# First layer's experts: rows gathered through a list of tokens instead of scattered into sorted order

**Profile.** How to read it: one execution, slowest core, us unless ns; L and a number is a source line. 1 busy time by engine, 2 the same in 40 slices (tenths; PEclk the granted TensorE clock), 3 DMA queues, 4 the chain that set the end, 5 groups by cost and what they waited for, 6 DMA issues and landing times.

```text
span 3932.8 us, 47259 instructions
## 1 busy us (share of the span) xinstructions
PE 3583.7 (91%) x16340; PEld 2026.3 (52%) x16340; DVE 2517.5 (64%) x6414; ACT 1678.2 (43%) x3112; POOL 1144.0 (29%) x1174
## 2 busy tenths in 40 slices
PE   8899999888989999899859999999899999999998
PEld 6477877445445544555435555555543333433332
DVE  4533433655899988898754444443567887777784
ACT  3344233232433344334423333233236666666666
POOL 0611111421455555555512222222221111011111
PEclk8999999989999999999979999999899999999999
DMA  4356555213656666666610000000111111111100
GB/s 164 138 178 207 204 191 180 83 33 118 185 190 212 200 201 193 207 199 196 199 66 3 1 0 1 0 0 1 38 25 25 24 27 33 32 30 29 32 19 22
DMA packets 121759, 382.07 MB, mean 97 GB/s; under 512 B 28240, under 2 KB 56032, under 8 KB 111536
## 3 DMA queue, kind: packets, MB, share of 16 engines
q0 software_dynamic: 57328, 301.90, 24.1%
q1 hardware_dynamic: 63104, 75.05, 6.7%
q10 hardware_dynamic: 1088, 2.10, 0.1%
HBM read 322.32 MB, written 31.20 MB: 90 GB/s over the span
## 4 chain that ended last, share of the span: by engine, by line
PE 61%; DVE 24%; ACT 6%; issue 4%; POOL 4%; DMA 2%; POOLq 0%; ACTq 0%; SPq 0%; DVEq 0%
PE ps L184 46%; PE ps L2476 5%; DVE pm L2624 5%; PE ps L1963 3%; DVE gathB L1622 2%; PE ps L1445 2%; DVE mi L1564 2%; DVE hacc L1606 2%; DVE ps L2627 2%; ACT P L2757 2%; POOL xs_sorted L1160 1%; DVE mx L1560 1%; POOL gathA L1761 1%; DVE fa L1872 1%; DMA gathA<-in_tab,idx 1%
## 5 line engine op out<-in xcount | busy, mean ns | idle before, releaser
L2757 ACT ACTIVATE P<-ps 128x512 f32<-128x512 f32 (+3 forms) x1280 | 586.8, 546 | 212.1 <-PE ps L184 210.5
L2624 DVE TENSOR_REDUCE pm<-ps 128x1 f32<-128x512 f32 x768 | 484.2, 683 | 112.6 <-PE ps L184 112.5
L1761 POOL DMA_INDIRECT gathB<-in_tab,idx x256 | 283.1, 1106 | 371.9 <-PE ps L1445 301.7
L184 PE MATMUL ps<-QS,KS 49*128 49x512 f32 (+3 forms) x1280 | 333.1, 420 | 17.1 <-DVE pm L2624 13.2
L1761 POOL DMA_INDIRECT gathA<-in_tab,idx x256 | 274.8, 1073 | 225.2 <-DVE gte L1578 147.5
L184 PE MATMUL ps<-KS,QS 48*128 48x512 f32 (+3 forms) x1280 | 305.5, 425 | 15.8 <-DVE pm L2627 6.3
L2476 PE MATMUL ps<-P,Va 128*32 128x512 f32 (+3 forms) x2560 | 307.7, 553 | 5.7 <-POOL P L2814 2.7
L2814 POOL TENSOR_SCALAR_AFFINE_SELECT P<-P 128x256 f32<-128x256 f32 x256 | 103.7, 409 | 707.9 <-ACT P L2757 707.5
L184 PEld LDWEIGHTS ps<-QS,KS 49*128 49x128 f32 x1280 | 157.7, 188 | 225.2 <-DVE pm L2624 81.5
L184 PE MATMUL ps<-f,K 128*128 128x512 f32 x1024 | 253.3, 399 | 13.9 <-POOL f L2221 11.4
L2627 DVE CUSTOM_DVE_ANT_0 ps<-ps,past 128x128 f32<-128x128 f32 (+3 forms) x512 | 239.6, 514 | 26.6 <-PE ps L184 24.7
(11 more groups left out here) (359 smaller groups left out, 6954.5 us busy)
## 6 DMA issues: line engine op xcount, KB each, us to landing
xs_sorted<-zero SPq DMA_DIRECT2D x1, 9088.0 KB, 33.9
xs<-xs_sorted SPq DMA_DIRECT2D x71, 128.0 KB, 2.2
ys_sorted<-ys SPq DMA_DIRECT2D x71, 128.0 KB, 1.7
KS<-hi SPq DMA_DIRECT2D x256, 32.0 KB, 2.0
QS<-hi SPq DMA_DIRECT2D x256, 32.0 KB, 2.0
gathA<-in_tab,idx POOLq DMA_INDIRECT x256, 5.6
gathB<-in_tab,idx POOLq DMA_INDIRECT x256, 5.1
KS<-lo SPq DMA_DIRECT2D x128, 32.0 KB, 2.0
```

What stands on the lines that cost most here:

```text
L184: m = pe.matmul(out, w, x, start=start and i == 0, stop=stop and i == len(pairs) - 1, skip_group_check=True)
L1761: pool.indirect_dma_start(out=(GA, GB)[half][:, h, :], out_offset=None, in_=d[f"tab{half}"], in_offset=bass.IndirectOffsetOnAxis(ap=idx[t ...
L2624: v = dve.tensor_reduce(m, p, AX.X, ALU.max)
L2757: act.activation(P_[:, hh, off:BW], psx.tile("s2", j, n, kt, pr, hh)[:, off:BW], ACT.Exp).then_inc(*psx.emptied(MN.act, "s2", j, n, kt, pr ...
```

**Timings so far.**

- median of 3 runs: 3947.79 us (3941.51 to 3949.03)
- the profiled execution: its own time, its span: 3934.69 us, 3932.8 us
- TensorE (PE) busy: 3583.7 us, 91%
- VectorE (DVE) busy: 2517.5 us, 64%
- ScalarE (ACT) busy: 1678.2 us, 43%
- GpSimd (POOL) busy: 1144.0 us, 29%
- mean granted TensorE clock: 0.948

**Reference program.**

```python
def _L0_ffn_ref(x, Wr, W1, W2, W3):
    xf = x.reshape(-1, C)                       # 4096 x 256
    gate_logits = xf @ Wr                       # 8 experts
    w, idx = jax.lax.top_k(gate_logits, 2)
    w = jax.nn.softmax(w, axis=-1)
    comb = jnp.sum(w[:, :, None] * jax.nn.one_hot(idx, 8), axis=1)
    h = jnp.einsum('nc,ech->neh', xf, W1)       # hidden 384
    g = jnp.einsum('nc,ech->neh', xf, W3)
    y = jnp.einsum('neh,ehc->nec', jax.nn.silu(h) * g, W2)
    return jnp.einsum('nec,ne->nc', y, comb).reshape(B, T, C)
```

**Change tried.** The rows are not scattered. ScalarE's token-major copies of the 32 chunks are written to DRAM (`x_rows`) in token order by four transfers. For each of the 64 pairs of choice and chunk, a position is split into a tile (`phi`) and a place within it (`plo`). VectorE compares both with a row of counted numbers, which gives 0/1 marks; GpSimd multiplies the marks of the tile by the token's number; and 64 products with accumulation on TensorE, in 8 batches of 8, give a table of 128 x 71 token numbers (`tok`). GpSimd gathers each tile's rows by it, five tiles ahead. The zero fill, the scatters and the read-back go. The gate products go to four banks, one per 8 chunks, and VectorE finds maxima and their indices group by group. `BEFORE` becomes 12 (after 9 new steps), and the weight of an attention step 1.4. The expert buffers are now parts of one tile, so that the marks can share their memory. The diff, cut:

```diff
-            BEFORE, AFTER = 60, 20
+            BEFORE, AFTER = 12, 20
-                weave((attn, 1.8), (experts, 1.0))
+                weave((attn, 1.4), (experts, 1.0))
...
@@ sp @@
-                sp.dma_start(XS.rearrange("(i p) c -> p i c", p=128), zero[:, :, :].broadcast_to([128, TILES, 256])).then_inc(
-                    *ZERO.tick("zero"))
-                def sorted_in(i):
-                    sp.wait_ge(*FF.pe.has("xT", i - NXS))
-                    sp.dma_start(xs[i % NXS][:, :], XS[i * 128:(i + 1) * 128, :]).then_inc(*XSL[i % NXS].tick(i))
...
+                for k in range(4):
+                    c, e = 9 * k, min(9 * k + 9, NC)
+                    sp.wait_ge(*FF.act.has("rows", (e - 1) // 2 * 2))
+                    sp.dma_start(XR[c * 128:e * 128, :].rearrange("(c p) k -> p c k", p=128),
+                                 FW[k][:, 0:(e - c) * 256].rearrange("p (c k) -> p c k", k=256)).then_inc(*ROWS.tick(k))
@@ pe_route @@
-                gates = psf.fill("gate", keep=True)
-                pe.wait_all(psf.freed("gate"))
                 for c in range(0, NC, 2):
+                    if c % 8 == 0:
+                        gates = psa.fill("gate", c // 8)
+                        pe.wait_all(psa.freed("gate", c // 8))
...
@@ pe_moe, after the rank products @@
+                p = psf.fill("tok", keep=True)
+                pe.wait_all(psf.freed("tok"))
+                for b in range(2 * NC // HOT):
+                    pe.wait_ge(*FF.dve.has("marks", b))
+                    pe.wait_ge(*FF.pool.has("marks", b))
+                    for m in range(HOT):
+                        q = pe.matmul(p[:, 0:TILES], lo1[b % 2][:, m, :], hi1[b % 2][:, m, :], start=b == 0 and m == 0,
+                                      stop=b == 2 * NC // HOT - 1 and m == HOT - 1, skip_group_check=True)
+                    q.then_inc(*FF.pe.tick("marks", b))
+                    yield
+                psf.unkeep("tok")
                 yield from delay(BEFORE)
@@ dve_route @@
+                for g in range(NC // 8):
+                    cs = range(8 * g, 8 * g + 8)
+                    dve.wait_ge(*FF.pe.has("gate", g))
...
@@ dve_moe @@
                 dve_places(dve)
+                yield
+                for b in range(2 * NC // HOT):
+                    ms = slice(b * HOT, (b + 1) * HOT)
+                    dve.wait_ge(*FF.dve.has("plo"))
+                    dve.wait_ge(*FF.pe.has("marks", b - 2))
+                    dve.tensor_tensor(hi1[b % 2], iot[:, None, 0:TILES].broadcast_to([128, HOT, TILES]),
+                                      phi[:, ms, :].broadcast_to([128, HOT, TILES]), ALU.is_equal).then_inc(*FF.dve.tick("hi", b))
+                    dve.tensor_tensor(lo1[b % 2], iot[:, None, :].broadcast_to([128, HOT, 128]),
+                                      plo[:, ms, :].broadcast_to([128, HOT, 128]), ALU.is_equal).then_inc(*FF.dve.tick("marks", b))
+                    yield
+                dve.wait_ge(*FF.pe.has("marks", 2 * NC // HOT - 1))
+                dve.tensor_copy(tok[:, :], psf.tile("tok")[:, 0:TILES]).then_inc(*psf.emptied(FF.dve, "tok"))
                 yield from delay(BEFORE)
@@ pool_moe @@
-                for c in range(NC):
-                    for s in range(2):
-                        pool.indirect_dma_start(out=XS, out_offset=bass.IndirectOffsetOnAxis(ap=posu[:, s, c:c + 1], axis=0),
-                                                in_=xtok[c], in_offset=None, bounds_check=TILES * 128 - 1,
-                                                oob_is_err=False).then_inc(*SCAT.tick(c, s))
...
+                def rows(i):
+                    pool.wait_ge(*FF.pe.has("xT", i - NXS))
+                    pool.indirect_dma_start(out=xs[i % NXS], out_offset=None, in_=XR,
+                                            in_offset=bass.IndirectOffsetOnAxis(ap=tok[:, i:i + 1], axis=0),
+                                            bounds_check=T - 1, oob_is_err=False).then_inc(*XSL[i % NXS].tick(i))
+                for b in range(2 * NC // HOT):
+                    c = b * HOT % NC
+                    pool.wait_ge(*FF.dve.has("hi", b))
+                    pool.tensor_tensor(hi1[b % 2], hi1[b % 2], idt[:, c:c + HOT, :].broadcast_to([128, HOT, TILES]),
+                                       ALU.mult).then_inc(*FF.pool.tick("marks", b))
```

More of the change, by code:

```diff
@@ L423, in layer0, with part @@
             fidx = sb("fidx", [128, TILES], U32)
-            zero = sb("zero", [128, 1, 256])
+            plo, phi = (sb(n_, [128, 2 * NC, 1]) for n_ in ("plo", "phi"))
+            idi = sb("idi", [128, NC], I32)
+            idt = sb("idt", [128, NC, 1])
+            tok = sb("tok", [128, TILES], U32)
             FW = [sb(f"FW{i}", [128, 2304]) for i in range(4)]
[L427 to L431, removed]
+            moe_ = sb("moe", [128, 256 * (NXS + 2 + 3 + 3 + 3)])
+            def part(at, n):
+                return moe_[:, at:at + n]
+            xs = [part(i * 256, 256) for i in range(NXS)]
+            ys = [part((NXS + i) * 256, 256) for i in range(3)]
+            xsT = [part((NXS + 3 + i) * 256, 256).rearrange("p (a b) -> p a b", a=2) for i in range(2)]
+            sil, hT = ([part((NXS + 5 + k) * 256 + i * 384, 384).rearrange("p (a b) -> p a b", a=3) for i in range(2)] for k in (0, 3))
             ph.close()
@@ L437, in layer0 @@
             F2 = [f[:, 1536:2304].rearrange("p (k c) -> p k c", k=3) for f in FW]
-            XS = nc.dram_tensor("xs_sorted", (TILES * 128, 256), F32).ap()
+            XR = nc.dram_tensor("x_rows", (T, 256), F32).ap()
             YS = nc.dram_tensor("ys_sorted", (TILES * 128, 256), F32).ap()
+            HOT = 8
+            lo1, hi1 = ([part(at + i * HOT * n, HOT * n).rearrange("p (a b) -> p a b", a=HOT) for i in range(2)]
+                        for at, n in ((0, 128), (2 * HOT * 128, TILES)))
             qh, kh = [QK[:, i, :] for i in range(2)], [QK[:, 2 + i, :] for i in range(2)]
             cv, dv = ([t_[:, :].rearrange("p (c t) -> p c t", c=4) for t_ in ts] for ts in (exa, exb))
-            W0, ZERO, SCAT = load("w0"), load("zero"), load("scatter")
+            W0, ROWS = load("w0"), load("rows")
             XSL, FWL = [load(f"xs{i}") for i in range(NXS)], [load(f"fw{i}") for i in range(4)]
@@ L473, in sp @@
                 sp.dma_start(vec[:, :], d["vec0"]).then_inc(*W0.tick("vec0"))
-                sp.wait_ge(*FF.dve.has("zero"))
-                sp.dma_start(XS.rearrange("(i p) c -> p i c", p=128), zero[:, :, :].broadcast_to([128, TILES, 256])).then_inc(
-                    *ZERO.tick("zero"))
-                def sorted_in(i):
-                    sp.wait_ge(*FF.pe.has("xT", i - NXS))
-                    sp.dma_start(xs[i % NXS][:, :], XS[i * 128:(i + 1) * 128, :]).then_inc(*XSL[i % NXS].tick(i))
-                sp.wait_ge(*SCAT.total())
-                for i in range(NXS - 1):
-                    sorted_in(i)
+                for k in range(4):
[3 more added lines that the diff above has]
+                                 FW[k][:, 0:(e - c) * 256].rearrange("p (c k) -> p c k", k=256)).then_inc(*ROWS.tick(k))
                 for i in range(TILES):
-                    if i + NXS - 1 < TILES:
-                        sorted_in(i + NXS - 1)
                     sp.wait_ge(*FF.dve.has("y", i))
@@ L652, in pe_route @@
                     for i in range(2):
-                        m = chain(pe, gates[:, (c + i) * 8:(c + i + 1) * 8], [(tokens(c + i)[:, k, :], Wr[:, k, :]) for k in range(2)])
-                m.then_inc(*FF.pe.tick("gate"))
-                psf.unkeep("gate")
+                        m = chain(pe, gates[:, (c + i) % 8 * 8:((c + i) % 8 + 1) * 8],
+                                  [(tokens(c + i)[:, k, :], Wr[:, k, :]) for k in range(2)])
+                    if c % 8 == 6:
+                        m.then_inc(*FF.pe.tick("gate", c // 8))
             def pe_moe(pe):
@@ L865, in own @@
                     dve.wait_ge(*FF.dve.now())
[L867 to L870, removed]
-                for c in range(NC):
[L872 to L877, removed]
+                for g in range(NC // 8):
+                    cs = range(8 * g, 8 * g + 8)
+                    dve.wait_ge(*FF.pe.has("gate", g))
+                    dve.tensor_copy(lg[:, 8 * g:8 * g + 8, :].rearrange("p a b -> p (a b)"), psa.tile("gate", g)[:, 0:64]).then_inc(
+                        *psa.emptied(FF.dve, "gate", g))
+                    own()
+                    for c in cs:
+                        i = dve.max(m8[:, c, :], lg[:, c, :])
+                    i.then_inc(*FF.dve.tick("m8", g))
+                    own()
+                    for c in cs:
+                        i = dve.max_index(ix[:, c, :], m8[:, c, :], lg[:, c, :])
+                    i.then_inc(*FF.dve.tick("ix", g))
                 dve.tensor_tensor(w8[:, 0, :], m8[:, :, 1], m8[:, :, 0], ALU.subtract).then_inc(*FF.dve.tick("w0"))
-                dve.wait_ge(*FF.dve.has("ix"))
```

(36 more changed lines are left out.)

**Effect.** Run time stayed within half a per cent, up by 0.34%.

| | before | after |
|---|---|---|
| median | 3945.14 us (3939.66 to 3955.52, 13 runs) | 3958.41 us (3950.87 to 3969.12, 12 runs) |
| ratio after / before | | 1.0034, 95% interval 1.0022 to 1.0045 |
| the profiled execution: time, span | 3934.69 us, 3932.8 us | 3964.86 us, 3963.0 us |
| TensorE busy | 3583.7 us | 3618.8 us |
| VectorE busy | 2517.5 us | 2536.8 us |

The kernel became slower by 13 us.

A forecast was written before the change was run, and what follows sets the result against it. TensorE is nearly always busy between 200 and 700 us, so only the layer's two ends count: front minus 2, back minus 14, zero fill minus 1, about minus 17 us, giving 3931 us, 3908 to 3953 in 8 of 10 cases.

The forecast's parts named there:

- the price of making the list of tokens: Front of the layer: marks on VectorE some 15 us, TensorE's passes at most 15; first attention block some 20 us later.
- routing in groups: Front: finding the maxima in groups of eight chunks hides most of TensorE's 5.3 us wait for the routing, minus 5 us.
- no waits for scattered rows and their weights: Ahead of the first expert products: waits of 7.43 us for sorted rows and 4.91 for weights go, minus 12 us.
- clock: First 24 matmuls behind those waits: they take 4.54 us where 2.84 is usual; minus 5 us for the clock.
- tail: Last tile to last combination: weight 1.4 leaves about 26 attention steps instead of 20, filling idle time, minus 14 us.
- zero fill: The removed zero fill was not waited for, so its removal gains only 1 us.
- together the first attention block comes later by some 20 us: Front: VectorE's marks and TensorE's passes, with TensorE standing until the first batch is made, delay attention by some 20 us.
- TensorE's 128 passes: List products at the front: at most 15 us at the 0.118 us of a full-clock pass.
- The forecast's own slower case: TensorE at half clock through the marks, 30 us on it, gathers still bound the tail: near 3962 us; slower 0.14.
- the forecast of 15 us for VectorE's marks: Front, VectorE: eight batches of marks at about 1.2 us per 1,024 elements and 0.7 per 568, some 15 us.

**Why the prediction was wrong.**

The forecast was 3931 us with a range of 3908 to 3953; the kernel took 3958 us, 13 us slower than before and not 14 to 17 faster. One term of the sum was badly mis-sized, the price of making the list of tokens. The other terms together came out about as forecast, though not each of them was measured.

**The main cause.** Making the list of tokens (0/1 marks on VectorE and GpSimd, 64 products on TensorE) costs 48 to 51 us, and the forecast gave it 20. With the marks and products left out, and all else of the change kept, the kernel took 3907.8 us (ratio 0.9914 to the kernel before, interval 0.9886 to 0.9942, which leaves some 12 us either way); with them it took 3958.4. The other terms forecast (routing in groups 5, no waits for scattered rows and their weights 12, clock 5, tail 14, zero fill 1) add up to 37 us of gain; measured together they gave 34 to 38. So close a match is partly luck, given that interval. The step that failed is this one: "together the first attention block comes later by some 20 us". In the trace the first value products of attention came at 153.97 us and not 99.67, 54 us later; 5 of those lie ahead of the list (the products that give the ranks, last before the list, began at 87.92 us instead of 83.15).

**Where the 20 went wrong.** The forecast priced TensorE's 128 passes at 0.118 us, taken from products with 128 columns at full clock, and called the 15 us an upper bound. Only the last batch of 16 ran like that throughout (1.90 us, 0.119 each); the seven before it took 3.2 to 3.7 us each, and all eight 26.3 us. And it let TensorE's and VectorE's 15 us lie beside each other and beside attention. They didn't: TensorE waited for marks 23.5 us in five places, ahead of and between its own 26.3 us of products, and the attention products that could have filled the waits stand behind them in its order. Against the kernel without a list, the stretch from the rank products to the first tile is 49 us longer, 85.4 instead of 36.2: 26 us are the list's products, 19 are waits beyond the 4.3 us there were without it, and 4 are attention products at half clock. Either part costs by itself. With the products run on marks for two batches only, the kernel lost 43 us against the one without a list; in its trace the products are 23.1 us and waits for the first two batches of marks another 17.2. With the marks made and no products it lost 28 us by the ratios; VectorE was busy 24.02 of 25 us there, 13.84 of them on marks, and attention's products waited 18 us for it. Together they cost less than the sum, but more than twice the forecast.

**The clock.** From 100 to 134 us the granted clock was 0.50, which is 1.2 GHz; in the first 28 of these TensorE was busy 18.20 us, 14.49 of them on the list's products, and waited for marks in between. It rose to 2.4 GHz at about 134 us, within attention's wide query and key products, fell again in the batch that followed a wait of 3.66 us (0.57 from 140 to 147 us), and was at full speed from about 152 us. The Trainium skill, page "TensorE: Matmul & The Clock Gate", section "What's actually happening", says that the throttled state is the default and that activity releases it; the trace agrees in kind, with 3.66 us per 16 passes ahead of a rise and 1.90 behind one. Activity alone doesn't always do it: in the routing TensorE was busy without a gap and fell to half clock (last section). The forecast's own slower case, half clock through the marks, some 30 us of products and a tail still bound by the gathers, gave 3962 us, and slower had been given a chance of 0.14. Its half clock came true. But it named no waits between the batches, which cost more than the half clock did on the products (19 us against 11), and the tail did gain. That its number came within 4 us of the measured one is partly luck. The kernel before already showed the warning: half clock through all of 78 to 92 us, right ahead of where the marks were to go. (It was no proof: without the list the same stretch of the trace had a clock of 0.87.)

**The place of the marks.** That they stand ahead of attention's first block looked like the fault. With the list moved eight expert steps back, the waits for marks fell from 23.5 to 15.2 us, the products took 25.2 us instead of 26.3, and the kernel took 3954.6 us, within its uncertainty of 3958.4. This move didn't help; a place in which both waits and half clock are gone wasn't found, so what one would be worth isn't shown.

**The other terms.** The waits for sorted rows and weights ahead of the first tile (7.4 and 4.9 us) are down to 0.3 us, and the first 24 products behind them take 2.94 us instead of 4.54. The new weave was to gain 14 us at the tail; with the old constants put back the changed kernel took 3968.5 us, 10 us more. It did so although TensorE still waits 21.5 us for combined results at the tail, 25.6 before. Grouped routing alone in the kernel before took 3939.3 us against 3945.8, in line with the forecast of 5 us, but its interval (0.9976 to 1.0004) also holds no gain.

**What stays open.** The first layers of the two traces differ by 31 us and the medians of the kernels by 13. Ten of the 31 stand ahead of the list, in the gate products of the routing: in the trace of the changed kernel TensorE was at half clock from about 42 to 49 us and again from about 52 us on, in that of before from 59 us on, and the grouping wins 5 of the 10 back. In all seven traces with grouped routing the clock fell earlier (50.6 to 55.2 us) than in the one without, so whether the grouping itself brings the fall forward, and so loses what it gains, is open. Nor is it shown what a full clock would be worth: no run held it up through the products. An estimate from the traces: at the 1.90 us of the last batch all eight would take 15.2 us and not 26.3, which with the 4 us on attention products makes some 15 of the 49 us half clock, another 15 plain work and 19 waits.

**What to carry to other kernels.**

Price small products at the clock that the stretch in question has, and take the full-clock figure only where the rows around it show full clock. A replacement that moves work from an idle engine (64 scatters, 84 us on GpSimd that cost TensorE 12 us of waits) to the two engines that bound the stretch must be paid nearly in full: add their times to the path, and don't set them side by side until the trace shows both idle there. If one engine feeds the other batch by batch, add the waits of each batch too: here they were 19 us beside 26 of products. When a change has several parts, give each its own term; here one run without the costly part showed that the other parts alone were worth 0.86%.

**What the runs showed of the hardware.**

VectorE operations with both inputs in SBUF stretched when they started while a GpSimd multiplication of marks ran. VectorE and GpSimd in the changed kernel:

```profile
112.33 2.05 POOL L1205 TENSOR_TENSOR moe<-moe,idt 128x568 f32<-128x568 f32 x1 [11.38 <-DVE moe L978]
...
117.65 2.05 POOL L1205 TENSOR_TENSOR moe<-moe,idt 128x568 f32<-128x568 f32 x1 [3.27 <-DVE moe L978]
```

```profile
113.30 1.62 DVE L754 TENSOR_TENSOR exb<-exb,exa 128x512 f32<-128x512 f32 x1
...
116.83 0.74 DVE L978 TENSOR_TENSOR moe<-iot,phi 128x568 f32<-128x568 f32 x1
...
118.63 1.68 DVE L978 TENSOR_TENSOR moe<-iot,phi 128x568 f32<-128x568 f32 x1
```

The subtraction at 113.30 us takes 1.62 us, and 0.68 to 0.74 for the same operation in the kernel before; the comparison takes 1.68 us at 118.63 and 0.74 at 116.83. Both long ones start inside a GpSimd multiplication and end 0.5 to 0.6 us behind its end (114.38 and 119.70 us). Two more start so in that trace, and they too take 1.62 and 1.68 us; the other six comparisons for `phi` take 0.74 or 0.75. The Trainium skill, page "SBUF — State Buffer", section "Terms", says that the two engines arbitrate for a shared port pair, held for the full instruction, and that the loser waits; these rows agree. It adds about 1 us to each such operation, two of them comparisons for the marks, which the forecast of 15 us for VectorE's marks had left out.

The point at which the clock falls moves by several microseconds between executions of the same products. The last gate product of the routing ended at 74.9, 78.2 and 84.1 us in three kernels whose TensorE program is the same up to there: the change without its list, with products alone, and whole; the clock fell at 55.2, 51.6 and 52.3 us. They fell to half clock although TensorE was busy without a gap (8.00 of 8.00 us from 52 to 60 us in the changed kernel, at a granted clock of 0.52); what runs there are products with 8 columns and transposes. In the whole one it had been at half clock from about 42 to 49 us too, also without a gap, and in the other two it had not.
